# Eight-head attention re-associated in an eight-core chain of five small blocks

### What is the reference?

```python
def _L3_attn_ref(x, Wq, bq, Wk, bk, Wv, bv, Wo, bo):
    ...
    q = (x @ Wq.T + bq).reshape(b, s, h, hd)
    k = (x @ Wk.T + bk).reshape(b, s, h, hd)
    v = (x @ Wv.T + bv).reshape(b, s, h, hd)
    scores = jnp.einsum('bqhd,bkhd->bhqk', q, k) / jnp.sqrt(jnp.float32(hd))
    attn = jax.nn.softmax(scores, axis=-1)
    ctx = jnp.einsum('bhqk,bkhd->bqhd', attn, v).reshape(b, s, h * hd)
    return ctx @ Wo.T + bo
...
t = t + _L2_ffn_ref(_ln_t(t), ...)
t = t + _L3_attn_ref(_ln_t(t), ...)
t = t + _L3_ffn_ref(_ln_t(t), ...)
x = _from_tokens(t, x)
```

### Which lines change?

The product of a head, softmax weights by tokens by folded matrix, is associated the other way: for a pair of heads TensorE first multiplies the tokens by both heads' folded matrices (`tokens_out`), ScalarE and VectorE split the result into `u_hi` and `u_lo`, and the turned softmax weights then weigh it (`weigh3`) into one PSUM bank, in which all eight heads and the residual stream add up. So the head's sums are needed before the turn: ScalarE's exponentials collect them, VectorE takes the reciprocal, GpSimd scales `p3` (VectorE for the last head, whose roundings are also done in two halves). The bank holds channels on partitions, so at the end it is copied (`yt`) and turned back for the last layer norm. Folded matrices are split into `mo_hi` and `mo_lo` during the experts. Left out of the diff below are declarations, the placing of some PSUM tiles, and calls of `inverse_deviation` that now name their source.

```diff
@@ -298,8 +301,8 @@
         A8_BANK, A_BANK = 7, (4, 5)
         XT_BANK, Q2_BANK, S2_BANK, PT2_BANK, U2_BANK, OUT2_BANK = (0, 1), (6, 7), (2, 3), (6, 7), 0, (2, 3)
         ROUTE_BANK, H_BANK, EO_BANK, WF_BANK = 7, (3, 4, 2, 1), (5, 6, 0), 4
-        S3_BANK, PT3_BANK, CTX3_BANK, Q3_BANK, OUT3_BANK = (0, 1), (2, 3), (4, 5), 6, 7
-        XSUM_BANK, F1_BANK, F_BANK, RES_BANK = (0, 7), (1, 2, 3, 4), 5, 6
+        S3_BANK, PT3_BANK, U3_BANK, Q3_BANK, ACC_BANK = (0, 1), (2, 3), (5, 4), 6, 7
+        YT_BANK, XSUM_BANK, F1_BANK, F_BANK, RES_BANK = (0, 3), (6, 5), (1, 2, 3, 4), 0, ACC_BANK
         @block.sync
...
@@ -373,14 +376,15 @@
                     pool.wait_ge(norm_done[0], NCH)
                 st.link(pool.tensor_tensor(w1_hi[:, e, :], w1[:, e, :], zeros[:, :], ALU.add))
                 pool.tensor_tensor(w1_lo[:, e, :], w1[:, e, :], w1_hi[:, e, :].bitcast(F32), ALU.subtract).then_inc(w1_split, 1)
-            pool.wait_ge(norm_done[2], NCH)
-            flat = xs[:, 1, :, :].rearrange("p c f -> p (c f)")
-            st.link(pool.tensor_tensor(xs_hi[:, :, :].rearrange("p c f -> p (c f)"), flat, zeros[:, :], ALU.add))
-            pool.tensor_tensor(xs_lo[:, :, :].rearrange("p c f -> p (c f)"), flat,
-                               xs_hi[:, :, :].rearrange("p c f -> p (c f)").bitcast(F32), ALU.subtract).then_inc(xs_split, 1)
             pool.wait_ge(loaded["wf2"], 16)
             pool.tensor_scalar(wf2h[:, :, :], wf2[:, :, :], 0.5, 0.0, ALU.mult, ALU.add)
             pool.tensor_scalar(fb2h[:, :], bcol(B_FB2), 0.5, 0.0, ALU.mult, ALU.add).then_inc(wf2_scaled, 1)
+
+            for h in range(HEADS - 1):
+                pool.wait_ge(rr3_done, h + 1)
+                for c in range(NCH):
+                    i = pool.tensor_scalar(p3[:, h % 2, c, :], p3[:, h % 2, c, :], rr3[:, h, c:c + 1], 0.0, ALU.mult, ALU.add)
+                i.then_inc(pn3_done, 1)
         @block.tensor
...
@@ -725,81 +729,94 @@
                 i.then_inc(s3_ready, 1)
             def turn3(h):
-                pe.wait_ge(exp3_done, NCH * (h + 1))
+                if h == HEADS - 1:
+                    pe.wait_ge(pl3_done, 1)
+                else:
+                    pe.wait_ge(pn3_done, h + 1)
                 if h >= 2:
                     pe.wait_ge(ptlo_done, h - 1)
                 for k in range(NCH):
                     for c in range(NCH):
-                        i = pe.transpose(PS[:, PT3_BANK[h % 2], T * k + P * c:T * k + P * c + P], p3[:, h % 2, c, P * k:P * k + P], ident)
+                        i = pe.transpose(pt3_place(h, k)[:, P * c:P * c + P], p3[:, h % 2, c, P * k:P * k + P], ident)
                 i.then_inc(pt3_ready, 1)
-            def context3(h):
-                pe.wait_ge(pthi_done, h + 1)
-                if h == 0:
-                    pe.wait_ge(wf_done, 1)
-                if h >= 2:
-                    pe.wait_ge(ctx3_done, h - 1)
-                outp = PS[:, CTX3_BANK[h % 2], 0:T]
-                for n, (l, k) in enumerate(((xs_hi, 0), (xs_hi, 1), (xs_lo, 0), (xs_lo, 1))):
-                    pe.matmul(outp, l[:, k, :], pt_hi[:, h % 2, k, :], start=(n == 0), stop=False)
-                pe.wait_ge(ptlo_done, h + 1)
+            def tokens_out(u):
+                pe.wait_ge(mohi_done, u + 1)
+                pe.wait_ge(molo_done, u + 1)
+                if u == 0:
+                    pe.wait_ge(q3lo_done, 2)
+                elif u == 1:
+                    pe.wait_ge(q3lo_done, 3)
+                else:
+                    pe.wait_ge(u3lo_done, u - 1)
                 for k in range(NCH):
-                    i = pe.matmul(outp, xs_hi[:, k, :], pt_lo[:, h % 2, k, :], start=False, stop=(k == NCH - 1))
-                i.then_inc(ctx3_ready, 1)
-
-            def out3(h):
-                pe.wait_ge(ctx3_done, h + 1)
-                if h == 1 or h >= 3:
-
-                    pe.wait_ge(out3_added, NCH * max(1, h - 1))
-                for c in range(NCH):
-                    i = pe.matmul(out3_place(h)[:, (C + 1) * c:(C + 1) * c + C + 1], ctx3[:, h % 2, P * c:P * c + P],
-                                  mo[:, h, :], start=True, stop=True)
-                i.then_inc(out3_ready, 1)
+                    outp = PS[:, U3_BANK[u % 2], T * k:T * k + T]
+                    at = slice(P * k, P * k + P)
+                    w_hi = mo_hi[:, 2 * u:2 * u + 2, :].rearrange("p h c -> p (h c)")
+                    w_lo = mo_lo[:, 2 * u:2 * u + 2, :].rearrange("p h c -> p (h c)")
+                    pe.matmul(outp, x_hi[:, 1, at], w_hi, start=(k == 0), stop=False)
+                    pe.matmul(outp, x_hi[:, 1, at], w_lo, start=False, stop=False)
+                    i = pe.matmul(outp, x_lo[:, 1, at], w_hi, start=False, stop=(k == NCH - 1))
+                i.then_inc(u3_ready, 1)
+
+            def weigh3(h):
+                u, s = divmod(h, 2)
+                pe.wait_ge(u3hi_done, u + 1)
+                outp = PS[:, ACC_BANK, 0:T]
+                for k in range(NCH):
+                    pe.wait_ge(pthi_done, h + 1 + (k if h == HEADS - 1 else 0))
+                    pe.matmul(outp, u_hi[:, u % 2, k, s, :], pt_hi[:, h % 2, k, :], start=False, stop=False)
+                pe.wait_ge(u3lo_done, u + 1)
+                for k in range(NCH):
+                    pe.matmul(outp, u_lo[:, u % 2, k, s, :], pt_hi[:, h % 2, k, :], start=False, stop=False)
+                for k in range(NCH):
+                    pe.wait_ge(ptlo_done, h + 1 + (k if h == HEADS - 1 else 0))
+                    i = pe.matmul(outp, u_hi[:, u % 2, k, s, :], pt_lo[:, h % 2, k, :], start=False,
+                                  stop=(h == HEADS - 1 and k == NCH - 1))
+                i.then_inc(pu3_ready, 1)
             pe.wait_ge(loaded["wf1"], 16)
             pe.matmul(PS[:, WF_BANK, :], in_s[:, S_LIFT:S_LIFT + P], wf1raw[:, :], start=True, stop=True).then_inc(wf_ready, 1)
-            keep_clock(8, PT3_BANK[1])
+            keep_clock(7, PT3_BANK[1])
             pe.wait_ge(b2_added, 1)
             pe.wait_ge(moe_added, NCH * E)
             transpose_tokens(2, xs[:, 1, :, :])
-            keep_clock(2, PT3_BANK[1])
+            for c in range(NCH):
+                pe.matmul(PS[:, ACC_BANK, P * c:P * c + P], tok[:, c, :], ident, start=(c == 0), stop=False)
             pe.wait_ge(xhi_act, 2)
             pe.wait_ge(xhi_dve, 2)
+            pe.wait_ge(wf_done, 1)
             q3(0)
             q3(1)
             s3(0)
             s3(1)
+            tokens_out(0)
             q3(2)
-            for i in range(1, HEADS + 3):
-                if i <= HEADS:
-                    turn3(i - 1)
+            for i in range(1, HEADS + 2):
                 if i + 1 < HEADS:
                     s3(i + 1)
-                if i == 2:
-                    pe.wait_ge(xs_split, 1)
-                if HEADS <= i <= HEADS + 1:
-                    context3(i - 2)
-                if i >= 3:
-                    out3(i - 3)
-                if 2 <= i < HEADS:
-                    context3(i - 2)
+                if i < HEADS:
+                    turn3(i - 1)
+                if i % 2 == 0 and i // 2 < UNITS:
+                    tokens_out(i // 2)
+                if i >= 2:
+                    weigh3(i - 2)
+                if i == HEADS - 1:
+                    turn3(i)
                 if i == 3:
                     q3(3)
-
-            keep_clock(4, F1_BANK[0])
-            pe.wait_ge(out3_added, NCH * HEADS)
-            for c in range(NCH):
-                pe.matmul(PS[:, RES_BANK, P * c:P * c + P], tok[:, c, :], ident, start=(c == 0), stop=False)
+            for c in range(NCH):
+                pe.wait_ge(yt_done, c + 1)
+                pe.transpose(PS[:, YT_BANK[c], 0:P], yt[:, P * c:P * c + P], ident).then_inc(yt_ready, 1)
             keep_clock(5, F1_BANK[0])
             for c in range(NCH):
                 pe.wait_ge(psum_done, c + 1)
                 pe.matmul(PS[:, XSUM_BANK[c], 0:P // 2], centred[:, c, :], psum_s[:, c, :], start=True, stop=True).then_inc(xsum_ready, 1)
             for c in range(NCH):
                 pe.wait_ge(norm_done[3], c + 1)
-                i = pe.matmul(PS[:, RES_BANK, P * c:P * c + P], xf[:, c, :], ident, start=False, stop=(c == NCH - 1))
+                i = pe.matmul(PS[:, RES_BANK, P * c:P * c + P], xf[:, c, :], ident, start=(c == 0), stop=(c == NCH - 1))
             i.then_inc(res_ready, 1)
             pe.wait_ge(xsum_done, NCH)
             for n in range(FC):
...
@@ -922,6 +939,9 @@
                 for hc in range(HC):
                     act.activation(hT[:, e % 2, hc, :], PS[:, H_BANK[e % len(H_BANK)], T * hc:T * hc + T], ACT.Gelu,
                                    bias=bcol(B_B1 + HC * e + hc)).then_inc(gelu_done, 1)
+                if 1 <= e <= UNITS:
+                    act.wait_ge(m_copied, 3)
+                    act.activation(mo_hi[:, 2 * e - 2:2 * e, :], mo[:, 2 * e - 2:2 * e, 0:C], ACT.Identity).then_inc(mohi_done, 1)
                 if e == 5:
```

(131 more changed lines are left out.)

### What does the profiler show before the change?

One profiled execution on the slowest core, in us unless ns is written; L12 is line 12 of the kernel. 1 busy time (PEld: TensorE's weight loads), 2 busy tenths in 40 slices (PEclk: granted clock), 3 DMA queues, 4 the chain that ended last, 5 costly groups with the idle time before them and its releaser, 6 DMA issues.

```text
span 91.3 us, 1894 instructions; the slowest of 8 cores (90.6 to 91.3 us)
## 1 busy us (share of the span) xinstructions
PE 84.7 (93%) x675; PEld 75.2 (82%) x675; DVE 59.2 (65%) x205; ACT 47.1 (52%) x113; POOL 24.0 (26%) x48
## 2 busy tenths in 40 slices
PE   5998986999998999999999999999999999999980
PEld 5896683888765987789999989889999998999870
DVE  4446351699647559694863546938698888689820
ACT  4130345347652438144964667436897767841650
POOL 6060089999993048000000000080000000000000
PEclk9999999999999999999999999999999999999999
DMA  2999999997000000000000000000000000000001
GB/s 31 226 219 255 296 288 324 334 338 259 20 0 0 0 11 4 0 0 0 0 7 0 0 0 0 0 0 7 0 0 0 0 4 0 7 0 0 0 0 57
DMA packets 2058, 6.14 MB, mean 67 GB/s; under 512 B 241, under 2 KB 1026, under 8 KB 1794
## 3 DMA queue, kind: packets, MB, share of 16 engines
q1 hardware_dynamic: 2048, 6.03, 22.5%
q10 hardware_dynamic: 2, 0.00, 0.0%
HBM read 5.90 MB, written 0.13 MB: 66 GB/s over the span
## 4 chain that ended last, share of the span: by engine, by line
PE 77%; DVE 9%; ACT 5%; DMA 4%; issue 3%; DVEq 0%; ACTq 0%
PE PS L660 8%; PE PS L391 5%; PE PS L744 4%; PE PS L733 4%; PE PS L756 4%; DMA in_a<-dram_a 4%; PE PS L443 3%; PE PS L479 3%; PE PS L492 3%; PE PS L457 2%; PE PS L644 2%; PE PS L747 2%; PE PS L645 2%; PE PS L649 2%; PE PS L719 2%
## 5 line engine op out<-in xcount | busy, mean ns | idle before, releaser
L391 PE MATMUL PS<-zeros 128*128 128x128 f32 x100 | 15.8, 305 | 1.1 <-POOL zeros L333 1.1
L391 PEld LDWEIGHTS PS<-zeros 128*128 128x128 f32 x100 | 14.4, 218 | 2.2 <-POOL zeros L333 1.1
L660 PE MATMUL PS<-w,hT 128*128 128x128 f32 x64 | 8.4, 278 | 0.0
L1218 DVE SCALAR_TENSOR_TENSOR tok<-PS,comb,tok 128x128 f32<-128x128 f32 x16 | 4.9, 347 | 5.3 <-PE PS L660 5.3
L660 PEld LDWEIGHTS PS<-w,hT 128*128 128x128 f32 x64 | 7.7, 192 | 0.5 <-issue 0.5
L923 ACT ACTIVATE hT<-PS,in_b 128x256 f32<-128x256 f32 x16 | 6.6, 470 | 3.0 <-PE PS L660 3.0
L949 ACT ACTIVATE p<-PS,mn 128x256 f32<-128x256 f32 x16 | 6.7, 475 | 1.1 <-DVE mn L1239 0.5
L374 POOL TENSOR_TENSOR w_hi<-w,zeros 128x256 fp32r<-128x256 f32 x8 | 5.9, 743 | 4.8 <-DVE xs L1127 4.8
L378 POOL TENSOR_TENSOR xs_hi<-xs,zeros 128x256 fp32r<-128x256 f32 x1 | 0.7, 730 | 23.4 <-DVE xs L1127 23.4
L355 POOL TENSOR_TENSOR wfold<-wraw 128x1143 f32<-128x1143 f32 x3 | 6.3, 2087 | 0.0
L375 POOL TENSOR_TENSOR w_lo<-w,w_hi 128x256 fp32r<-128x256 f32 x8 | 5.9, 739 | 0.6
(11 more groups left out here) (245 smaller groups left out, 208.7 us busy)
## 6 DMA issues: line engine op xcount, KB each, us to landing
w<-dram_w SPq DMA_DIRECT2D x2, 1024.0 KB, 14.4
wraw<-dram_wv SPq DMA_DIRECT2D x1, 576.0 KB, 6.6
woT<-dram_wo SPq DMA_DIRECT2D x1, 576.0 KB, 9.0
wraw<-dram_wq SPq DMA_DIRECT2D x1, 576.0 KB, 9.8
wraw<-dram_wk SPq DMA_DIRECT2D x1, 576.0 KB, 11.1
wf1raw<-dram_wf SPq DMA_DIRECT2D x1, 256.0 KB, 15.4
wf<-dram_wf SPq DMA_DIRECT2D x1, 256.0 KB, 15.5
in_b<-dram_b SPq DMA_DIRECT2D x1, 251.5 KB, 3.8
```

The source lines that it names most:

```text
L391: pe.matmul(PS[:, bank, 0:P], zeros[:, 0:P], zeros[:, 0:P], start=True, stop=True)
L660: i = pe.matmul(PS[:, bank, at:at + C], hT[:, e % 2, hc, P * c:P * c + P], w2[:, e, hc, :], start=(hc == 0), stop=(hc == HC - 1))
```

### What were the times without the change?

| | before |
|---|---|
| times of three runs | 93.36, 94.75, 95.62 us |
| profiled execution, its own time | 93.27 us |
| span of the slowest core in it (all: 90.6 to 91.3) | 91.3 us |
| granted TensorE clock of the cores | 0.997 to 1.0 |
| PE busy | 84.7 us (93%) x675 |
| PE weight loads busy | 75.2 us (82%) x675 |
| VectorE (DVE) busy | 59.2 us (65%) x205 |
| ScalarE (ACT) busy | 47.1 us (52%) x113 |
| GpSimd (POOL) busy | 24.0 us (26%) x48 |
| chain that ended last, by engine | PE 77%, DVE 9%, ACT 5%, DMA 4%, issue 3% |

### Did it help?

The edit saved 1.0% of the run time.

| | before | after |
|---|---|---|
| median time | 93.25 us | 92.27 us |
| ratio, 95% interval | | 0.9898 (0.9871 to 0.9926) |
| profiled execution, its own time | 93.27 us | 92.54 us |
| span of the slowest core (all cores) | 91.3 (90.6 to 91.3) | 90.7 (89.9 to 90.7) |
| granted TensorE clock of the cores | 0.997 to 1.0 | 1.0 |

The change makes the kernel 1.0% faster, about 0.95 us (93.25 x 0.0102). Two of the three times known before the prediction lay well above the four taken since (93.05 to 93.25 us), so the median before is now 93.25 and not 94.75.

What follows compares the result with a forecast made beforehand. It took TensorE to bound the eight-head block: 0.7 us saved there, 0.9 saved behind the last exponential and 1.3 given back in the late heads, in sum -0.3 us. It predicted 94.4 us, between 92.8 and 96.2.

Steps and rivals of the forecast that it cites:

- The base: Whole kernel before the change: its time taken as 94.75 us, the median of three times, from which the saving was subtracted.
- The tail: From the last exponential to the last layer norm's statistics: about 3.3 us, then about 1.3, saving about 0.9 us.
- TensorE's saved 0.7 us: Eight-head loop: removing `out3` (3.6 us) and adding 24 passes of `tokens_out` (2.9 us) saves TensorE 0.7 us.
- The give-back: Late heads of the eight-head loop: the least, exponential and reciprocal loop sets their pace and costs 1.3 us.
- The ring of least, exponentials and reciprocal: Per head, VectorE and ScalarE wait on each other in turn: some 1.9 us plus hand-overs, against TensorE's 1.8 in late heads.
- GpSimd's price: Between exponential and turn: GpSimd's scaling of one head takes about 0.63 us, the time of one 128x512 instruction.
- The rival: Strongest way to slower: 16 exponentials each take 0.2 us more for sums, all passed on, 97.0 us; chance of slower 0.17.
- The mixture of experts: Stage ahead of the eight heads: it should hide the eight new splits of the folded matrices.

### Why was the prediction wrong, and where it was right?

The forecast was 94.4 us (92.8 to 96.2), 0.3 us below a base of 94.75, most likely a change of less than 2% either way. Measured were 92.27 us, 0.9898 of the kernel before (0.9871 to 0.9926): 1.0% faster, 0.95 us, and below the range.

**The main cause of the gain is the way from the end of the last head's exponentials to the end of the last layer norm's aggregates, which shrank from 5.72 to 4.84 us; the eight-head loop ahead of it became 0.21 us longer.** With four heads instead of eight in both kernels that way was 6.10 and 4.84 us, so the gain does not come per head. With the last head scaled by GpSimd and rounded whole, like the others, the way was 5.38 us and the kernel 0.9974 of the one before: 0.54 of the 0.88 us are due to the last head's special treatment. The other 0.34 come with the rest of the change, which leaves a copy and a turn back behind the last weighing in place of a context copy, an output product, a reciprocal and two additions; which of these gives how much, no run shows.

Point by point:

- *The base was wrong, and that step put the time out of the range.* The forecast took the median of the three times, 94.75 us, though the profiled execution of the same kernel had taken 93.27. Seven times put it at 93.25, 1.5 lower. With that base the same saving of 0.3 us gives 92.95, and the range moved with it, 91.3 to 94.7, holds the 92.27. The saving itself was a third of the 0.95 measured.
- *The tail was right.* It was to save 0.9 us, with about 3.3 us from the last exponential to the last weighing and 1.3 from there to the end of the statistics. On the slowest core it was 3.4 and 1.2, and on the mean of the cores 0.88 were saved.
- *TensorE's saved 0.7 us failed as a step.* The forecast set eight heads' output products (3.6 us) against the 24 new passes that multiply the tokens by the folded matrices (2.9 us) and took the difference as time, because the chain of waits ran through TensorE almost without a gap. It did not ask where in TensorE's program these passes stand. Of the 32 passes of output products only 12 stood ahead of the last head's scores, and 12 stood behind the last exponential, where the forecast had counted the tail's saving apart. Of the 24 new passes 18 stand ahead of the last scores. So the last scores ended 16.28 us after the first query product instead of 15.70, 0.58 later and not earlier. What passes are worth depends on their place: with sixteen passes of 0.12 us left out of the kernel before, the two that stand ahead of the fourth head's exponentials gave nothing, the next eight 0.94 us, and the six behind the last exponentials nothing. With as many left out of the changed kernel its loop was 0.24 us shorter, by the fifth head; the last three heads stayed at 1.84 to 1.89 us each.
- *The give-back was in the wrong place.* The loop was forecast 0.6 us longer (1.3 given back, 0.7 saved) and became 0.21 us longer. That the sum came within 0.4 us is luck, as both of its terms had the wrong place and sign: TensorE came later in the early heads instead of earlier, and the late heads, which were to lose, won. The ring of least, exponentials and reciprocal was forecast at 1.9 us per head plus hand-overs and measured 1.84 with them, sum reading included. But the forecast had it cost time in the late heads, where it is shorter than the 2.09 to 2.30 us that the old kernel took. The loss is in the early heads, 1.32 us by the fifth, and the late ones win 1.11 back. At the fifth head the exponentials wait for the rounding of queries whose products TensorE ends 1.22 us later than before. With GpSimd's scaling out and the turn put back ahead of the next scores, 0.58 of the 1.32 went away, and the loop was 0.16 us shorter than before the change. For the rest, TensorE's new passes ahead of the early heads and VectorE's new instruction of 0.68 us are read from the traces only.
- *GpSimd's price was a third too low:* 0.93 us per head against the 0.63 taken from one larger instruction. In the last three heads it was hidden: with it left out they took 1.86 to 2.03 us each, no less than the 1.84 to 1.89 with it. At the last head's turn it would not have been, and VectorE did that one in 0.62.
- *The rival,* 0.2 us for each of sixteen sums passed on in full, named a price that came out (0.21 us each), though no row stood behind it. Its 97.0 us does not follow from its own terms: 94.75 plus 3.2 less the two savings of 0.7 and 0.9 is 96.35. And the price is not passed on in full. The reading overlaps the next exponential, so a pair of exponentials plus readings takes 1.02 us (75.84 to 76.86) against 0.85 before: 0.17 per head and not 0.4.
- *The mixture of experts, which runs ahead of the eight heads, did hide the splits of the folded matrices:* from their first product to the first query product it took 17.71 us after, 17.76 before.

The stages add up to -0.70 us and the two profiled executions differ by 0.73 (93.27 and 92.54), while the medians of seven differ by 0.95 (0.69 to 1.20). Four other executions of the changed kernel took 92.14 to 92.27, about 0.3 less than its profiled one. The missing 0.25 us is thus a difference between executions of one kernel; where it lies in them stays open.

### What carries over to other kernels?

An engine busy 93% and on the chain nearly everywhere paces some stretches in full and others not at all, and work taken from it counts only where it stands. So put the passes that a change removes and adds in the engine's program order, and count them up to the last result that the next stretch waits for. Here the whole loop's sum said 0.7 us less, and the part ahead of the last scores was longer. What stands behind that point belongs to the tail, and is counted there once.

What comes behind the last pass of the loop has nothing to overlap with, so the cheapest gain is there. A quicker engine for one scaling and roundings by halves, for the last head alone, carried most of the gain: without them the kernel was at 0.9974 of the one before, with them at 0.9898. And take the base from the execution whose profile is read, not from a median of few times that scatter by 2%.

### What was unexpected of the hardware?

ScalarE's exponential with a sum is two instructions in the trace, `ACTIVATE` (481 ns mean) and `ACTIVATION_READ_ACCUMULATOR` (211 ns). The second starts before the first is over, and the next exponential before the second is over: the two exponentials start 0.46 us apart (75.84, 76.30). Without sums a pair took 0.85 us, so with 475 ns each they started 0.37 apart. A sum thus costs about 0.09 us and not its 0.21; behind the second exponential, too, its reading ends 0.09 us later (76.77, 76.86).

The Trainium skill, page "ScalarE: Activation LUTs", section "What ACT_TABLE_LOAD costs", gives for an activation with a per-partition bias about 280 ns plus 0.833 ns per element. That is an estimate of 493 ns for 256 elements, and the trace agrees, with 481 ns.

GpSimd scaled 512 elements a partition in 627 ns as one instruction and in 0.93 us as two of 256 (480 ns each). The two cases differ in their scalar as well (a constant there, a per-partition value here), and no run tells which of the two makes the difference.

The time of an execution was 1.7 to 2.1 us above the span of its slowest core in the kernels here, except in the old kernel with four heads, where it was 2.7 to 3.0 us in three of four executions. Within one kernel it mostly kept to 0.1 us, from kernel to kernel it moved by up to 0.3. Small differences are therefore better taken from stages inside the span.
